# Norm sums, prelu halves and residual additions moved between engines in a fused mixer, scan and FFN kernel

**Profile.** The page is one execution under the profiler, slowest core; times in us unless marked ns, Lnnn a source line. Parts: engine busy times, 40 slices in busy tenths (PEclk is TensorE's granted clock), DMA queues, the critical chain, the costliest instruction groups (busy, mean ns, idle before and its releaser), DMA issues.

```text
span 267.3 us, 3275 instructions; the slowest of 8 cores (261.1 to 267.3 us)
## 1 busy us (share of the span) xinstructions
PE 238.7 (89%) x981; PEld 88.6 (33%) x981; DVE 226.1 (85%) x322; ACT 129.9 (49%) x211; POOL 155.1 (58%) x85
## 2 busy tenths in 40 slices
PE   7999997999999959999999999999929994988790
PEld 3532232334433312333433333333312342333450
DVE  3667659677979939799999999999999997899994
ACT  1494121143594287548944794479411352131840
POOL 3300303357227967998999899989953791481101
PEclk9999769599799998999999999999986998699996
DMA  7696442000004430144214421443041000000002
GB/s 195 215 359 163 49 60 29 0 0 2 1 8 48 57 44 2 21 49 58 34 16 48 57 38 13 49 58 42 11 48 20 0 2 1 0 0 2 0 1 59
DMA packets 7448, 12.43 MB, mean 47 GB/s; under 512 B 1956, under 2 KB 2212, under 8 KB 7432
## 3 DMA queue, kind: packets, MB, share of 16 engines
q1 hardware_dynamic: 6992, 11.24, 25.1%
q10 hardware_dynamic: 440, 1.00, 1.2%
HBM read 6.07 MB, written 0.39 MB: 24 GB/s over the span
## 4 chain that ended last, share of the span: by engine, by line
PE 59%; DVE 13%; issue 4%; ACT 4%; DVEq 0%
PE psum L644 58%; DVE states L1256 3%; ACT psum L513 1%; DVE states L1124 1%; DVE states L1251 1%; DVE stat L1220 1%; DVE x_mid L1221 0%; DVE gamma L1161 0%; DVE x_sq L1225 0%; DVE y_gate L1170 0%; DVE x_sq L1222 0%; DVE stat L1219 0%; DVE stat L1223 0%; ACT L470 0%; ACT L477 0%
## 5 line engine op out<-in xcount | busy, mean ns | idle before, releaser
L513 ACT ACTIVATE psum<-psum,a_neg 128x512 f32<-128x512 f32 x96 | 60.4, 661 | 74.2 <-PE psum L644 74.1
L644 PE MATMUL psum<-delta,pick 32*128 32x512 f32 x192 | 71.7, 653 | 0.0
L644 PE MATMUL psum<-du,pick 32*128 32x512 f32 x148 | 54.1, 658 | 11.4 <-DVE states L1124 9.2
L361 POOL TENSOR_TENSOR front<-gamma,c_all 128x1024 f32<-128x1024 f32 x24 | 56.3, 2354 | 12.0 <-DVE gamma L1161 9.3
L361 POOL TENSOR_TENSOR front<-states,c_all 128x1024 f32<-128x1024 f32 x19 | 44.6, 2356 | 30.0 <-DVE x_mid L1230 7.0
L1124 DVE TENSOR_TENSOR states<-psum,b_all 128x1024 f32<-128x1024 f32 x37 | 44.8, 1210 | 8.3 <-PE psum L644 4.2
L1161 DVE TENSOR_TENSOR_SCAN states<-psum,states 128x512 f32<-128x512 f32 x38 | 46.1, 1250 | 0.7 <-ACT psum L513 0.6
L644 PEld LDWEIGHTS psum<-delta,pick 32*128 32x128 f32 x192 | 21.7, 189 | 34.4 <-issue 31.6
L361 POOL TENSOR_TENSOR gamma<-states,c_all 128x1024 f32<-128x1024 f32 x4 | 9.4, 2348 | 37.6 <-DVE states L1161 21.0
L1161 DVE TENSOR_TENSOR_SCAN gamma<-psum,gamma,states 128x512 f32<-128x512 f32 x24 | 29.2, 1266 | 0.1
L644 PE MATMUL psum<-zeros 128*128 128x512 f32 x52 | 28.5, 650 | 0.0
(11 more groups left out here) (138 smaller groups left out, 286.0 us busy)
## 6 DMA issues: line engine op xcount, KB each, us to landing
u_drive<-du SPq DMA_DIRECT2D x22, 256.0 KB
gamma<-in_gamma_t SPq DMA_DIRECT2D x8, 512.0 KB, 7.4
ssm_weights<-in_pack_ssm ACTq DMA_DIRECT2D x1, 708.0 KB, 7.5
front<-in_first SPq DMA_DIRECT2D x1, 504.0 KB, 4.9
ffn_weights<-in_pack_ffn SPq DMA_DIRECT2D x1, 360.0 KB, 11.3
out<-x_rms SPq DMA_DIRECT2D x1, 256.0 KB, 2.7
mix_weights<-in_pack_mix ACTq DMA_DIRECT2D x1, 128.5 KB, 6.7
resid<-in_txt ACTq DMA_DIRECT2D x1, 128.0 KB, 5.0
```

The source lines that it names most:

```text
L361: g_.tensor_tensor(y_part(J), h[d][:, 2 * j:2 * j + 2, :], c_all[:, u % 2, :].rearrange("p (o t) -> p o t", o=1).to_broadcast([P, 2, CH]), ...
L513: a.activation(o[:, :], o[:, :], ACT.Exp, scale=a_neg[:, n:n + 1]).then_inc(decay_done, 1)
L644: return t_.matmul(o, lhsT, rhs, start=start, stop=stop, **kw)
```

**Starting point.**

| what | value |
|---|---|
| time, median of 3 (lowest to highest) | 270.04 us (268.93 to 278.64) |
| the profiled execution: its time, its span | 269.07 us, 267.3 us |
| cores in that execution | 261.1 to 267.3 us |
| TensorE busy, share of the span | 238.7 us, 89% |
| VectorE | 226.1 us, 85% |
| GpSimd | 155.1 us, 58% |
| ScalarE | 129.9 us, 49% |
| weight loads (overlap TensorE) | 88.6 us, 33% |

**Reference program.**

```python
h = prelu((d_gamma * (q @ k.T)) @ v @ Wo + bo)        # 1024 x 64
h = concat([h, txt])                                  # 1536 x 64
n = layernorm(h)
def mixer(n):                                         # fw, and bw on the reversed n
    x, z  = split(rmsnorm(n, w) @ in_proj.T)          # 128 channels
    xc    = silu(conv4(x) + conv_b)
    dt, B, C = split(xc @ x_proj.T)
    delta = softplus(dt @ dt_w.T + dt_b)
    s_t   = exp(delta * A) * s_(t-1) + delta * B * xc # 128 channels x 16 states
    y     = (sum over states of s * C + xc * D) * silu(z)
    return y @ out_proj.T + n
h = h + mixer_fw(n) + mixer_bw(n)
sel = the 767 tokens of largest weights (layernorm(h) @ wr + br)
out = h + layernorm(h), with gelu-FFN(layernorm(h)) * weight added at sel
```

**Change tried.** Four image and last-norm sums, prelu's two halves and the residual additions leave VectorE. The bias of the mixer's output is a matmul with the identity that starts the bank, and so is the old residual ahead of a unit's output projection. ScalarE makes relu(y) and relu(-y), and VectorE joins them in one operation. ScalarE sums squares, one activation for each tile of 128 tokens, with the mean as bias and an accumulated output, and writes the centred values and the new residual in the same way. The last unit's chunk keeps its sums on VectorE. In the text unit, the two halves of du are swapped (rotated by 64 partitions), and the states of the forward direction are stored rotated by 8, so that other pairs of image memory come free first. The queues of all engines are put in another order around units 0 and 1, and `keep_clock` matmuls there are gone.

```diff
 ScalarE, new functions:
+            def sum_up(target, x, func, done, **kw):
+                for t in range(TC):
+                    last = a.activation(target[t], x[t], func, **{k: f[t] if k in ("bias", "accum_out") else f for k, f in kw.items()})
+                last.then_inc(done, 1)
+            def relus(hh):
+                act.wait_ge(y_mm, hh + 1)
+                at_least(act, prelu, hh)
+                y = (SIDE, Y_BANK)[hh][:, 0:TC * DM].rearrange("p (t d) -> p t d", t=TC)
+                a.activation(y_over[:, :, :], y, ACT.Relu)
+                a.activation(y_under[:, :, :], y, ACT.Relu, scale=-1.0).then_inc(halves_done, 1)
+            def mean_and_squares(c):
+                act.wait_ge(s1_done, c + 1)
+                a.activation(stat[:, c, MIDDLE, :], stat[:, c, S1, :], ACT.Copy, scale=1.0 / DM)
+                a.activation(stat[:, c, MEAN, :], stat[:, c, S1, :], ACT.Copy, scale=-1.0 / DM).then_inc(mean_done, 1)
+                act.wait_ge(mean_done, c + 1)
+                sum_up([x_sq[:, c, t, :] for t in range(TC)], tokens_of(resid, c), ACT.Square, var_done,
+                       bias=each(stat[:, c, MEAN, :]), accum_out=each(stat[:, c, VAR, :]))
...
+            def middle(c):
+                sum_up([x_mid[:, c, t, :] for t in range(TC)], tokens_of(resid, c), ACT.Identity, middle_done,
+                       bias=each(stat[:, c, MEAN, :]))
+            def new_resid(c):
...
+                for t in range(TC):
+                    last = a.activation(resid[:, TC * c + t, :], x_mid[:, c, t, :], ACT.Identity,
+                                        scale=stat[:, c, SLOPE, t:t + 1], bias=stat[:, c, MIDDLE, t:t + 1])
+            def copy_out(u):
...
+                if c in FINAL_ORDER[:2] and u == last_unit(c):
+                    sum_up(tokens_of(resid, c), [o[:, t * DM:(t + 1) * DM] for t in range(TC)], ACT.Copy, added,
+                           accum_out=each(stat3[:, S1, tiles(c)]))
+                else:
+                    a.activation(resid[:, tiles(c), :], o[:, 0:TC * DM].rearrange("p (t d) -> p t d", t=TC), ACT.Copy)\
+                        .then_inc(added, 1)
 ScalarE, order (session: table load, silus, table load):
             def session(u):
                 nc.scalar.preload_act_table_set("silu_and_others")
+                if u == 1:
+                    silu_z(0)
+                silu_x(u, SIDE)
                 if u == 2:
-                    silu_z(0)
                     silu_z(1)
-                silu_x(u, SIDE)
...
             retained(0)
             decays(2)
+            relus(0)
+            mean_and_squares(0)
+            decays(3)
+            variance(0)
             root(0)
-            decays(3)
+            middle(0)
             z_copy(0)
             decays(4)
             normed(0)
-            z_copy(1)
+            session(1)
             decays(5)
+            raw(1)
+            decays(6)
             retained(1)
-            decays(6)
-            session(1)
-            raw(1)
             softplus(1)
...
+                    if (u, j) == (1, 2):
+                        session(2)
 TensorE:
+                mm(o[:, 0:TC * DM], ident, W["b_o"].rearrange("p (o d) -> p o d", o=1).to_broadcast([P, TC, DM]), stop=False)
...
+            def stood(u):
...
+                mm(o[:, 0:TC * DM], ident, resid[:, tiles(c), :], stop=False)
...
             mixer_out(0)
-            keep_clock(3)
-            keep_clock(3)
...
             conv_z(0)
-            keep_clock(4)
...
+                first = (32 * strip(J, i) + turned) % P
+                rows = slice(first, first + 32)
 VectorE:
-            def prelus(hh):
-                v.tensor_tensor(y_bias[:, :, :], y, bias, ALU.add).then_inc(prelu, 1)
-                v.tensor_scalar(y_neg[:, :, :], y_bias[:, :, :], 0.0, W["slope"][:, 0:1], ALU.min, ALU.mult).then_inc(prelu, 1)
-                v.scalar_tensor_tensor(resid[:, tiles(hh), :], y_bias[:, :, :], 0.0, y_neg[:, :, :], ALU.max, ALU.add)\
+            def prelu_and_sum(hh):
+                v.scalar_tensor_tensor(resid[:, tiles(hh), :], y_under[:, :, :], slope_neg[:, 0:1], y_over[:, :, :], ALU.mult, ALU.add)\
+                v.tensor_reduce(stat[:, hh, S1, :], resid[:, tiles(hh), :], AX_X, ALU.add).then_inc(s1_done, 1)
+            def image_norm(c):
...
+                steps = [
+                    *newton(both, RSTD, VE),
+                    lambda: v.tensor_tensor(x_rms[:, c, :, :, :], twice, factor, ALU.mult),
+                    lambda: v.tensor_scalar(st(SLOPE), st(RSTD), 2.0, 1.0, ALU.mult, ALU.add),
+                ]
...
+                if turn_of(u):
+                    for half, signal in ((0, first_half_done), (1, du_done)):
+                        rows, to = slice(DM * half, DM * half + DM), slice(DM - DM * half, P - DM * half)
+                        v.tensor_tensor(du[to, u % 2, :], delta[rows, u % 2, :], xc[rows, d, cols(c)], ALU.mult)\
...
-            def add_out(u):
-                v.tensor_tensor(x, x, o[:, 0:TC * DM].rearrange("p (t d) -> p t d", t=TC), ALU.add).then_inc(added, 1)
...
-                if u == NU - 2 and j == 6:
+                if u == NU - 2 and j == 7:
                     norm3(0, BEFORE_ROOT)
```

More of the change, by code:

```diff
@@ L255, in unit_before, with last_unit @@
             return UNITS.index((d, before)) if 0 <= before < NC else None
+        def last_unit(c):
+            return max(k for k in range(NU) if UNITS[k][1] == c)
         def chunk_ready(c):
@@ L393, in _ @@
                         half_c_product(u, j)
-                    if u == 1 and j == 0:
+                    if u == 0 and j == 5:
                         g_.memset(xl_t[:, :], 1.0).then_inc(ones_row, 1)
@@ L437, in retained, with tokens_of, each @@
                 a.activation(r_t[:, hh, :], Y_BANK[:, :], ACT.Copy).then_inc(ret_copied, 1)
+            def sum_up(target, x, func, done, **kw):
+                for t in range(TC):
+                    last = a.activation(target[t], x[t], func, **{k: f[t] if k in ("bias", "accum_out") else f for k, f in kw.items()})
+                last.then_inc(done, 1)
+            def tokens_of(ap, c):
+                return [ap[:, TC * c + t, :] for t in range(TC)]
+            def each(ap):
+                return [ap[:, t:t + 1] for t in range(TC)]
@@ L589, in _ @@
                         decays(pair(u, j) + 2)
+                    if (u, j) == (NU - 2, 7):
+                        root3(0)
+                    if (u, j) == (1, 0):
+                        normed(1)
+                        z_copy(2)
+                    if (u, j) == (1, 1):
+                        new_resid(1)
+                    late = 1 if u == 1 else 0
                     if u + 1 < NU:
-                        late = 1 if u == 1 else 0
-                        if j == late:
+                        if j == 0 and u > 1:
                             session(u + 1)
@@ L696, in conv_z @@
                     pe.wait_ge(prep_v, 2)
-                    pe.wait_ge(prelu, 1)
+                    pe.wait_ge(halves_done, 1)
+                if u == 1:
+                    pe.wait_ge(prep_v, 7)
+                    pe.wait_ge(c_copied, 2)
                 at_least(pe, added, u - 2)
@@ L789, in skip @@
                 if u == 0:
-                    pe.wait_ge(prelu, PRELU_OPS + 1)
+                    pe.wait_ge(halves_done, 2)
                 pe.wait_ge(prep_v, 7)
@@ L893, in _ @@
             conv_z(0)
-            keep_clock(4)
+            score(6)
             for i in range(2):
                 spread_delta(4, i)
-            score(6)
+            retain(5)
             turn(0)
-            retain(5)
-            pe.wait_ge(prep_v, 7)
-            conv_z(1)
             score(7)
+            conv_x(1, SIDE)
+            spreads(5, 5)
+            raw_delta(1)
             retain(6)
-            spreads(5, 5)
+            spreads(6, 6)
             retain(7)
-            spreads(6, 6)
+            for i in range(2):
+                spread_delta(7, i)
             mixer_out(1)
[L911 to L915, removed]
             pe.wait_ge(pick_done, 5)
@@ L919, in _ @@
             for i in range(2):
-                spread_delta(7, i)
-            spreads(8, 8)
-            c_rows(1)
+                spread_du(8, i)
+            for i in range(2):
+                spread_delta(8, i)
             for i in range(2):
                 spread_du(9, i)
-            for J in (4, 5):
+            c_rows(1)
+            spreads(9, 10)
+            skip(0)
+            for J in (0, 1):
                 sums(J)
-            turn(1)
-            spreads(9, 10)
-            conv_z(2)
+            conv_z(1)
+            for J in range(2, 6):
+                sums(J)
             for J in range(PAIRS, END):
                 u, j = divmod(J, PAIRS)
+                if (u, j) == (NU - 1, 1):
+                    weight_rows(0)
                 if J + 2 < END:
@@ L935, in _ @@
                         keep_clock(J + 2)
```

(89 more changed lines are left out.)

207 lines of the change are left out of this document (138 added, 69 removed).

**Forecast.** The prediction took VectorE to bound the kernel from about 58 us on. 14 us of its queue plus the shortened waits gave a ceiling of about 19 us, from 270.0 to 251; less 4, it forecast 255 us, range 247 to 264.

**After the run.** New time over old: 0.945, so faster.

The changed kernel took 254.66 us (median of 4 runs, 253.7 to 255.95) against 269.93 us (median of 4, 268.93 to 278.64). The ratio is 0.945, 95% interval 0.938 to 0.952: faster by 5.5%. The profiled execution took 253.7 us with a span of 251.9 us.

What follows compares the result with a forecast made beforehand.

Steps and rivals of the forecast that it cites:

- VectorE bounds the kernel: From about 58 us on, VectorE was taken as the limit: busy 83.3 of 86.0 us from 105 to 191 us.
- 6.4 us for both image chunks: In the image chunks, VectorE loses two prelu passes, five norm passes and small statistics each: some 3.2 us, 6.4 for both.
- About 5.3 us of sums and 2.5 us of additions: Two of three last norms lose about 5.3 us on VectorE; six residual additions going to TensorE save 2.5 us.
- the one slow mean: In the last norms, a mean averages 0.69 us because one of them took most of the 2.1 us.
- The gate waits 4.1 us; I count nearly all of it: The first unit's gate waits 4.1 us for a late silu; run a session earlier, nearly all is saved.
- The rival named in the prediction: Small ScalarE activations and the moved session delay decays: 45 at 0.3 us, 13 us of scan waits, time near 272 us.
- The 1.8 us wait for the softplus should shrink: The second unit's softplus wait of 1.8 us should shrink, since that unit's silu moves ahead.
- I take off 4, since the first stage is paced partly by TensorE: 4 us taken off the gain: TensorE partly paces the first stage, and ScalarE gains some 45 small activations between decays.

**Why the prediction was right.**

It forecast 255 us (247 to 264) and 254.66 was measured. The size came out right, but several of its terms were not, and they offset one another; that the time fell so near to the forecast is in part luck.

The main cause: the first unit, the text chunk's scans interleaved with the token mixer, takes 40.7 us instead of 58.4 on the slowest cores, which is more than the 15.4 us by which the span fell. Three runs split these 17.7 us, all with TensorE's clock at 1.00 in that unit. The kernel before with two zero matmuls in TensorE's waits took 50.9 us for it (58.3 without them, same core): 7.4 us were half clock. The changed kernel with the image chunks' passes put back on VectorE, and zero matmuls in TensorE's waits, took 44.4: 6.5 us more are the order of the queues and the rotated du, among it the end of the second chunk's norm, which the new order puts into the second unit (VectorE is busy 41.4 us in the first unit and not 43.7). The changed kernel itself with such zero matmuls took 40.5: 3.9 us are the passes, the same as the difference in VectorE's busy time. These are one core of each kernel. On another core of the kernel before the unit took 53.0 us at a clock of 0.97, and the two zero matmuls did not shorten it (52.9 at 0.94), so the share of the clock differs by core. The parts also overlap: undone one at a time in the changed kernel, without zero matmuls, the passes cost 6.6 us in the whole time, the earlier silu session 7.2, the rotation 2.8, the additions and last norms 6.1, together 23 where the change brought 15. In three of these four runs a stage has a lower clock than in the changed kernel on the same core (0.84 for 0.98, 0.87 for 0.93, 0.80 for 0.95), so half clock is a part of their cost; without the rotation it was 1.00 and 0.95 in the first two units of that core, no lower than in the changed kernel.

Point by point:

- "VectorE bounds the kernel." From the third unit to the first pair of the last it was busy 88.2 of 89.7 us before; after, it is 84.2 of 87.6, and TensorE is the fuller one with 86.2. It does not hold in the first unit, where VectorE sat idle for 14.6 us before and 3.2 after.
- "6.4 us for both image chunks." VectorE's busy time in the first two units fell by 4.8 us: by 6.2 in the first (43.8 to 37.5), while 1.4 came up in the second, where the second chunk's norm now ends. The two joinings of prelu's halves took back 1.7 us, as they ran beside GpSimd and took 0.77 and 1.74 us where the same operation took 0.43 before; without that it is the 6.4. As time it was worth 2.2 us up to the end of the second unit where TensorE's clock was kept in both kernels, and 6.6 in the whole time where it was not. This term was mis-sized both ways, because GpSimd, ScalarE's added queue and the clock were not in it.
- "About 5.3 us of sums and 2.5 us of additions." With five of the six additions and the sums put back on VectorE the kernel took 6.1 us more, and a forecast without the one slow mean would have said 6. But the traces of before and after differ by only 2.1 us from the third unit to the first pair of the last and by 0.1 in the rest of the last. In the first of these stretches VectorE lost 4.1 us of work and its idle time rose from 1.5 to 3.4 us, and with the additions back 2.8 us of work made it only 0.6 us longer (one core). In the other VectorE lost 2.3 us and the clock was 0.90 in both on the slowest core; with the additions and sums back it was 0.80 against 0.95 on one core, and the stretch 6.6 us longer. So the larger part of the 6.1 us stands where the clock is lower, which was not in the forecast; what the clock alone makes of it was not tried.
- "The gate waits 4.1 us; I count nearly all of it." This step failed. The wait at the gate is gone, but the session of the third unit's silus was only moved. It stands in ScalarE's queue between two pairs of decays, and behind the new residual:

ScalarE's timeline, kernel after:

```profile
83.51 1.24 ACT L603 ACTIVATE psum<-psum,a_neg 128x512 f32<-128x512 f32 x2 [1.31 <-PE psum L780]
84.66 1.43 ACT L521 ACTIVATE resid<-x_mid,stat 128x64 f32<-128x64 f32 x4
86.11 1.28 ACT L559 ACT_TABLE_LOAD   x1
87.40 0.69 ACT L546 ACTIVATE xc<-psum,ssm_weights 128x512 f32<-128x512 f32 x1
87.99 1.14 ACT L556 ACTIVATE sz<-sz 128x512 f32<-128x512 f32 x2
89.14 1.28 ACT L567 ACT_TABLE_LOAD   x1
90.44 1.24 ACT L603 ACTIVATE psum<-psum,a_neg 128x512 f32<-128x512 f32 x2
```

VectorE's, with the waits at its scans:

```profile
84.27 2.34 DVE L1354 TENSOR_TENSOR_SCAN gamma<-psum,states 128x512 f32<-128x512 f32 x2 [2.45 <-ACT psum L603]
...
91.23 2.34 DVE L1354 TENSOR_TENSOR_SCAN gamma<-psum,u_drive 128x512 f32<-128x512 f32 x2 [3.34 <-ACT psum L603]
```

  From 84.7 to 90.4 us ScalarE makes no decay, and the scan of pair 12 (pairs are counted from 0, eight to a unit) waits 3.34 us. The 2.45 us in front of the scan of pair 11 come from TensorE's queue, where the spread for that pair stands behind the gate matmul of the third unit, which waits for the second chunk's norm:

```profile
80.43 1.12 PE L780 MATMUL psum<-x_pair,gate_w 128*128 128x512 f32 x2 [1.28 <-ACT x_pair L541]
```

  The second unit grew from 32.2 to 37.4 us. With zero matmuls keeping the clock at 1.00 it took 35.4 and both waits stood, so 1.9 us of its growth is half clock (37.3 on that core without them); that the rest is these two waits was not tried by itself. The rival named in the prediction, small activations and a moved session that hold back decays, was at work, with 3.3 us in this unit and not 13.
- "The 1.8 us wait for the softplus should shrink." Right: it is gone. But it was worth more than 1.8 us. With the session in its old place that wait is 5.2 us and the kernel 7.2 us slower.
- "I take off 4, since the first stage is paced partly by TensorE." The stage was paced by TensorE (VectorE waited 8.8 us for it there in the kernel before), but the sign was wrong: that was the stage with the most to win.
- Left out altogether: the granted clock. The rows of the kernel before showed 0.93 from 58 to 82 us and 0.86 from 191 to 239 us, and no term was made of it. In the first unit it came up without zero matmuls, and not because TensorE waited less: TensorE stood idle for 3.1 us there before (busy 55.3 of 58.4) and 6.7 after (34.0 of 40.7). What kept the clock up is not shown.

How the clock moves can be read in TensorE's rows. In the kernel before (slowest core) a score's four instructions and a retain's, around 32 us, behind waits of 0.6 and 0.5 us and spreads that started one or two at a time (the clock is 0.50 from 31.5 to 35.5 us):

```profile
31.50 1.97 PE L644 MATMUL psum<-front,v_all 128*64 128x512 f32 x4
33.40 2.08 PE L644 MATMUL psum<-front 64*128 64x512 f32 x4
```

The same in the kernel after (clock 1.00):

```profile
31.27 1.13 PE L780 MATMUL psum<-front 64*128 64x512 f32 x4 [0.58 <-DVE states L1311]
32.33 1.08 PE L780 MATMUL psum<-front,v_all 128*64 128x512 f32 x4
```

Twice the time for the same instructions is the lower of the two levels (1.2 and 2.4 GHz). The Trainium skill, "TensorE: Matmul & The Clock Gate", Part 1, says that the throttled state is the default and that activity lifts it. The runs with zero matmuls in TensorE's waits agree in part: two of them brought 7.4 us on one core and nothing on another. What set the fall off in the kernel before is not shown: TensorE's longest wait in its first unit was 1.6 us, and the kernel after has a wait of 0.58 us and single spreads at the same place without a fall.

**What to carry to other kernels.**

Before summing the passes that leave an engine, look at the granted clock by stage and by core: if cores that run the same program differ by some us and those that take longer show a lower clock in one stage, a part of that stage is half clock, and one or two zero matmuls in TensorE's waits there tell how much can be had back (here 3.2 us of 269). Work moved off a full engine is worth its busy time at equal clock, less what it holds up in the queue it moves to; here 3.9 us of passes came down to 2.2 us on one core. When parts of a change are undone one by one and their costs sum to more than the whole, look for something that they share and that makes each dearer, as the clock did in three of the four here.

**What was not expected of the hardware.**

- On a page that shows TensorE busy for all of a stretch the clock can still be at half: from 32 to 36 us of the kernel before it was busy 4.00 of 4.00 us at a granted clock of 0.50. The eight instructions there took 4.0 us, and 2.2 in the kernel after.
- VectorE passes that read two operands in SBUF, and operations with scalars, took 0.57 to 2.52 us instead of 0.17 to 0.43 beside GpSimd, each until its instruction there had ended; a reduce did not. Holding GpSimd back there brought 5.0 us (266.25 to 261.29). The Trainium skill, "SBUF — State Buffer", section "Who interferes with whom", describes a port pair shared by the two engines that one holds for a whole instruction, and says that a reduce does not contend; these rows agree (a reduce within GpSimd's products took its 0.42 us). The changed kernel has two such cases left: the joinings of prelu's halves took 0.77 and 1.74 us.
- The sum that an activation accumulates is read out by an instruction of its own, of 0.19 us, behind each activation of 0.34 us. They overlap: these pairs start 0.33 us apart, and activations of the same size without a sum 0.24 us.
